# A residual added by DRAM to DRAM accumulating DMAs instead of by GpSimd inside attention

## What was changed

In the first three images attention no longer loads x: VectorE's row pass adds to acc as ScalarE wrote it, and acc is stored without x. GpSimd issues, for each of the four channel blocks, 16 DMAs that add a piece of 128 x 1,024 elements of x to the stored result, DRAM to DRAM: block 0 after each pair of groups in the projection of the next image, block 1 between its copies of k, blocks 2 and 3 after these. The last image adds x as before. The loop over images is unrolled in every engine's program, the feed order of the first three images has v alone, and the first x tiles, the weights and the first normalized parts of the next image are loaded and made during the last chunk.

```diff
...
-        FEEDS = [("v", 1, u) for u in range(NF)]
+        V_FEEDS = [("v", d, u) for d in (1, 0) for u in range(NF)]
+        X_FEEDS = [("v", 1, u) for u in range(NF)]
         for u in range(NF):
-            FEEDS += [("x", 0, u), ("v", 0, u)]
-        FEED_USES = [len(range(t, len(FEEDS), FEED)) for t in range(FEED)]
+            X_FEEDS += [("x", 0, u), ("v", 0, u)]
+        ROWS_BEGUN = V_FEEDS.index(("v", 0, 0)) + FEED + 1
+
+        def feeds(b):
+
+            return V_FEEDS if b < NB - 1 else X_FEEDS
+
+        def feed_uses(b, t):
+
+            return len(range(t, len(feeds(b)), FEED))
...
-            if NB > 1:
-                with eng.Fori(0, NB - 1) as b:
-                    body(b, True)
-            body(NB - 1, False)
+            for b in range(NB):
+                body(b, b < NB - 1)
...
+            def x_heads(b):
+                sp.dma_start(x_pair[0][:, :, 0:PIX], x_pix[b][:, :, 0:PIX]).then_inc(x_head, 16)
+                x_load(b, 0, 0)
+
+            def weights():
+                sp.dma_start(region_w[:], w_dram).then_inc(w_in, 16)
...
-                with sp.Fori(0, KC) as c:
+                def fill(c, turn):
                     m = b * KC + c
 
-                    for at, (kind, d, u) in enumerate(FEEDS):
-
+                    order = feeds(b)
+                    for at, (kind, d, u) in enumerate(order):
+
+                        if turn and at == ROWS_BEGUN:
+                            x_heads(b + 1)
                         t = at % FEED
                         ago = 0 if at >= FEED else 1
-                        kind0, d0, u0 = FEEDS[at - FEED] if not ago else FEEDS[t + (FEED_USES[t] - 1) * FEED]
+                        kind0, d0, u0 = order[at - FEED] if not ago else order[t + (feed_uses(b, t) - 1) * FEED]
                         last0 = u0 * PER + PER - 1
-                        if kind0 == "v":
+                        if ago and isinstance(c, int) and c == 0:
+                            pass
+                        elif kind0 == "v":
                             sp.wait_ge(att_done[last0 % S], step_done(m - ago, d0, last0))
                         else:
-                            sp.wait_ge(x_added, (m - ago + 1) * NG + last0 + 1)
+                            sp.wait_ge(x_added, (c - ago) * NG + last0 + 1)
                         rows = slice(u * FR, (u + 1) * FR)
                         if kind == "v":
                             if d == 0:
-                                src = v_rows_dram[bass.ds(c, 1), :, rows].rearrange("a w r n -> (a w) r n")
+                                src = v_rows_dram[lanes_at(c, 1), :, rows].rearrange("a w r n -> (a w) r n")
                             else:
-                                src = v_dram[:, bass.ds(c, 1), :, rows].rearrange("g a r w n -> g (a r) (w n)")
+                                src = v_dram[:, lanes_at(c, 1), :, rows].rearrange("g a r w n -> g (a r) (w n)")
                             sp.dma_start(v_feed[t].rearrange("p r t c -> p (r t c)"), src).then_inc(feed_in[t], 16)
                         else:
                             sp.dma_start(x_feed[t].rearrange("p (r w) -> p r w", r=FR),
                                          x_chunk[b][c][:, rows, :]).then_inc(feed_in[t], 16)
+
+                    if turn:
+                        for t in range(IN_W):
+                            kind, d, u = order[t + (feed_uses(b, t) - 1) * FEED]
+                            last = u * PER + PER - 1
+                            sp.wait_ge(att_done[last % S], step_done(m, d, last))
+                        weights()
+                        for s in range(S):
+                            sp.wait_ge(att_done[s], step_done(m, 0, NG - S + s))
+                        x_load(b + 1, 1, 1)
+
+                fill(0, False)
+                with sp.Fori(1, KC - 1 if more else KC) as c:
+                    fill(c, False)
+                if more:
+                    fill(KC - 1, True)
...
+                def residual(k, f):
+                    cut = lanes_at(f * PIECE, PIECE)
+                    pool.dma_start(out_rows[b - 1][k][:, cut], x_rows[b - 1][k][:, cut],
+                                   accum_op=ALU.add).then_inc(residual_in[k], 16)
+
+                def pair(j, q):
+                    for s in range(NS):
+                        group(j, q, s)
+                    if b > 0:
+                        residual(0, j * 2 + q)
+
+                group(0, 0, 1)
+                if b > 0:
+                    for s in range(S):
+                        pool.wait_ge(acc_out[s], STORED * b * KC + 16)
+                    residual(0, 0)
+                pair(0, 1)
                 with pool.Fori(1, NI // 2) as j:
                     for q in range(2):
-                        for s in range(NS):
-                            group(j, q, s)
+                        pair(j, q)
 
 
                 pool.wait_ge(qk_ready, (b + 1) * NG)
...
                     nc.gpsimd.tensor_copy(k_low_cols[n],
                                           k_low_pairs[:, :, n * UR // 2:(n + 1) * UR // 2, :].rearrange("p h j e -> p j h e")
                                           ).then_inc(k_low_ready, 1)
-
-                with pool.Fori(0, KC) as c:
-                    m = b * KC + c
+                    if b > 0:
+                        residual(1, n)
+                if b > 0:
+                    for k in range(2, KC):
+                        for f in range(UNITS):
+                            residual(k, f)
+
+                def chunk(c):
                     for s in range(S):
                         pool.wait_ge(bank_free[s], b * BANK_ALL + BANK_PROJ + BANK_SCORE + (c * 2 + 1) * NT + 1)
                     for u in range(NG):
                         if u % PER == 0:
-                            t = wait_feed(pool, m, "x", 0, u // PER)
+                            t = wait_feed(pool, b, c, "x", 0, u // PER)
                         part = acc[:, u * R:(u + 1) * R, :].rearrange("p r w -> p (r w)")
                         nc.gpsimd.tensor_tensor(part, part, x_feed[t][:, u % PER * PIX:(u % PER + 1) * PIX], ALU.add
                                                 ).then_inc(x_added, 1)
 
+                if not more:
+                    with pool.Fori(0, KC) as c:
+                        chunk(c)
+
             for s in range(NS):
                 pool.sem_inc(parts_ready[s], 1)
-            pool.sem_inc(x_added, NG)
             per_image(pool, image)
+            for k in range(KC):
+                pool.wait_ge(residual_in[k], 16 * UNITS * (NB - 1))
...
-                def chunk(c, stats):
+                def chunk(c, stats, turn=False):
                     m = b * KC + c
                     if stats:
                         stat_means(b + 1)
                         stat_moments(b + 1)
+                    if more:
+                        for s in range(S):
+                            dve.wait_ge(bank_free[s],
+                                        b * BANK_ALL + BANK_PROJ + BANK_SCORE + (c * 2 + 1) * NT + 1)
                     for u in range(NG):
                         s = u % S
-                        dve.wait_ge(x_added, (m + 1) * NG + u + 1)
+                        if not more:
+                            dve.wait_ge(x_added, c * NG + u + 1)
                         dve.wait_ge(att_done[s], step_done(m, 0, u))
                         part = acc[:, u * R:(u + 1) * R, :]
                         nc.vector.scalar_tensor_tensor(out=part, in0=bank4[:, s].rearrange("p (r n) -> p r n", r=R),
...
                                                        op0=ALU.mult, op1=ALU.add).then_inc(bank_free[s], 1)
                         if stats and u == NG // 2:
                             stat_variances(b + 1)
+                        if turn and u == NG // 2:
+                            head_parts(b + 1)
                     if stats:
                         stat_scales(b + 1)
 
                 chunk(0, more)
-                with dve.Fori(1, KC) as c:
+                with dve.Fori(1, KC - 1 if more else KC) as c:
                     chunk(c, False)
+                if more:
+                    chunk(KC - 1, False, True)
...
```

More of the change, by code:

```diff
@@ L236, in criss_cross_program @@
         x_added = sem("x_added")
+        residual_in = [sem(f"residual_in{k}") for k in range(KC)]
         pace = {e: sem(f"pace_{e}") for e in ("sp", "pool", "dve", "pe")}
@@ L262, in criss_cross_program @@
         out_chunk = out.rearrange("b (k p) h w -> b k p h w", p=P)
+        x_rows, out_rows = (a.rearrange("b (k p) h w -> b k p (h w)", p=P) for a in (x, out))
+        PIECE = H * W // UNITS
         by_row = (q_pair, k_high, k_low)
@@ L286, in per_image, with wait_feed @@
         def per_image(eng, body):
-            if NB > 1:
-                with eng.Fori(0, NB - 1) as b:
-                    body(b, True)
-            body(NB - 1, False)
+            for b in range(NB):
+                body(b, b < NB - 1)
```

(45 more changed lines are left out.)

## The computation

```python
def _criss_cross(q, k, v):            # b = 4, c = 512, h = w = 128
    e_row = einsum('bchw,bchi->bihw', q, k)
    e_col = einsum('bchw,bcjw->bjhw', q, k)      # diagonal set to -inf
    attn = softmax(concatenate([e_row, e_col], axis=1), axis=1)
    a_row, a_col = attn[:, :w], attn[:, w:]
    return einsum('bihw,bchi->bchw', a_row, v) + einsum('bjhw,bcjw->bchw', a_col, v)

n = group_norm(x)                     # 32 groups, no affine part
q, k, v = Wq n + bq, Wk n + bk, Wv n + bv        # 1x1 convolutions, 64, 64 and 512 channels
out = x + _criss_cross(q, k, v)                  # float32
```

## Baseline

| | us |
|---|---|
| median of 3 runs (3804.54 to 3809.37) | 3806.92 |
| the profiled execution's own time | 3810.45 |
| its span in the profile | 3808.7 |
| TensorE busy in matmuls | 2998.4 |
| GpSimd busy | 2213.2 |
| VectorE busy | 2048.2 |
| ScalarE busy | 1279.9 |
| DMA queue of the loads, share of 16 engines | 48.3% |
| DMA queue of the stores, share of 16 engines | 29.8% |

### Its profile

One profiled execution on the slowest core, in us unless ns is written; L12 is line 12 of the kernel. 1 busy time (PEld: TensorE's weight loads), 2 busy tenths in 40 slices (PEclk: granted clock), 3 DMA queues, 4 the chain that ended last, 5 costly groups with the idle time before them and its releaser, 6 DMA issues.

```text
span 3808.7 us, 75767 instructions
## 1 busy us (share of the span) xinstructions
PE 2998.4 (79%) x25884; PEld 1982.8 (52%) x25884; DVE 2048.2 (54%) x3144; ACT 1279.9 (34%) x3168; POOL 2213.2 (58%) x2068
## 2 busy tenths in 40 slices
PE   0799987666599997866669999685667999977666
PEld 0344446655544444766544444475664444466565
DVE  8666678322266668722246666862224555584222
ACT  0233337322233334732203333562221333364222
POOL 0699970444489995044459999214447999803444
PEclk9999998887799999888879999898788999988877
DMA  9798961899989893199998988149997777507999
GB/s 382 269 321 306 322 207 39 310 376 385 371 284 321 307 321 129 57 377 377 384 359 301 322 307 301 61 155 379 369 390 290 237 235 237 193 9 284 379 385 363
DMA packets 560309, 1085.57 MB, mean 285 GB/s; under 512 B 31648, under 2 KB 294816, under 8 KB 559520
## 3 DMA queue, kind: packets, MB, share of 16 engines
q1 hardware_dynamic: 190512, 680.59, 48.3%
q10 hardware_dynamic: 369648, 402.97, 29.8%
HBM read 678.71 MB, written 404.75 MB: 284 GB/s over the span
## 4 chain that ended last, share of the span: by engine, by line
PE 61%; DMA 21%; DVE 7%; POOL 4%; issue 3%; ACT 3%; SPq 0%; DVEq 0%; ACTq 0%; POOLq 0%
PE banks L493 55%; DMA feed_tiles<-v_rows_scratch 13%; POOL region_c L471 4%; DMA feed_tiles<-x_dram 3%; DVE region_b L962 3%; DMA out_dram<-region_c 2%; DMA region_a<-x_dram 2%; DVE region_c L980 2%; PE banks L518 2%; ACT region_c L783 1%; PE banks L580 1%; PE banks L581 1%; PE banks L612 1%; PE banks L578 1%; ACT region_c L769 1%
## 5 line engine op out<-in xcount | busy, mean ns | idle before, releaser
L493 PE MATMUL banks<-region_w,region_b 128*128 128x512 f16 x6144 | 1404.9, 379 | 4.7 <-issue 4.7
L471 POOL TENSOR_TENSOR region_c<-region_c,feed_tiles 128x512 f32<-128x512 f32 x352 | 437.4, 1266 | 1119.7 <-ACT region_c L783 941.7
L493 PEld LDWEIGHTS banks<-region_w,region_b 128*128 128x128 f16 x6144 | 595.5, 98 | 715.7 <-issue 35.7
L1056 DVE SCALAR_TENSOR_TENSOR region_c<-banks,region_c 128x512 f32<-128x512 f32 x512 | 353.1, 692 | 969.7 <-PE banks L493 572.5
L717 ACT ACTIVATE region_b<-banks 128x512 f16<-128x512 f32 x512 | 306.9, 599 | 816.2 <-PE banks L493 816.2
L932 DVE SCALAR_TENSOR_TENSOR region_b<-banks,region_b 128x512 f16<-128x512 f32 x512 | 352.6, 689 | 406.1 <-ACT region_b L717 402.0
L493 PE MATMUL banks<-region_b,region_w 128*128 128x128 f16 (+1 forms) x3840 | 510.6, 291 | 74.6 <-DVE region_b L897 43.9
L493 PE MATMUL banks<-region_a,feed_tiles 128*128 128x128 f16 x4224 | 352.2, 257 | 274.9 <-DMA feed_tiles<-v_rows_scratch 274.6
L493 PEld LDWEIGHTS banks<-region_a,feed_tiles 128*128 128x128 f16 x4224 | 317.4, 118 | 307.6 <-DMA feed_tiles<-v_rows_scratch 169.1
L493 PEld LDWEIGHTS banks<-region_b,region_w 128*128 128x128 f16 x3840 | 293.9, 101 | 264.8 <-issue 82.9
L783 ACT ACTIVATE region_c<-banks,vectors 128x512 f32<-128x512 f32 x512 | 339.9, 688 | 106.0 <-DMA out_dram<-region_c 73.8
(11 more groups left out here) (122 smaller groups left out, 4041.4 us busy)
## 6 DMA issues: line engine op xcount, KB each, us to landing
region_b<-x_dram SPq DMA_DIRECT2D x156, 1024.0 KB, 6.7
v_rows_scratch<-region_b ACTq DMA_DIRECT2D x128, 1024.0 KB, 5.6
v_scratch<-region_b ACTq DMA_DIRECT2D x128, 1024.0 KB, 8.0
out_dram<-region_c ACTq DMA_DIRECT2D x256, 512.0 KB, 6.7
feed_tiles<-x_dram SPq DMA_DIRECT2D x176, 512.0 KB, 8.4
feed_tiles<-v_rows_scratch SPq DMA_DIRECT2D x176, 512.0 KB, 8.7
feed_tiles<-v_scratch SPq DMA_DIRECT2D x160, 512.0 KB, 6.2
feed_tiles<-x_dram SPq DMA_DIRECT2D x64, 1024.0 KB, 7.3
```

The costliest lines, as they stand in the source:

```text
L471: nc.gpsimd.tensor_tensor(part, part, x_feed[t][:, u % PER * PIX:(u % PER + 1) * PIX], ALU.add).then_inc(x_added, 1)
L493: last = pe.matmul(dst, left[a](k), right[c](k), start=(at == 0), stop=(at == len(passes) - 1))
L1056: nc.vector.scalar_tensor_tensor(out=part, in0=bank4[:, s].rearrange("p (r n) -> p r n", r=R), scalar=ATT_DOWN, in1=part, op0=ALU.mult, op ...
```

## Measured

New time over old: 0.9695, so faster.

The median after is 3690.14 us (3686.93 to 3690.9, 4 runs), that of the kernel before beside it 3805.73 us. The ratio is 0.9695, with a 95% interval of 0.9683 to 0.9706: 115.6 us faster. The profiled execution has a span of 3687.9 us.

A forecast was written before the change was run, and what follows sets the result against it. The prediction took attention to be bound by DMA. From 3807 us it subtracted 270 us (240 in chunks, 30 at image boundaries) and added 135 us for accumulation, about 3672 us, with a range of 3540 to 3840 us.

The forecast's parts named there:

- Attention is bound by DMA bytes, not by GpSimd's adds: In attention: DMA is the bound, a chunk moving 33.6 MB at 376 GB/s, with a DMA share of 1.03.
- 20 us less per chunk, 240 us in twelve: Attention of the first three images: without loads of x each of 12 chunks gets 20 us shorter, 240 us in all.
- the 67 us of 25.2 MB at the old rate: Attention chunk without x: 25.2 MB at the unchanged 376 GB/s take 67 us.
- room for a hand-over: Between two attention chunks: the column pass still waits for the last store, about 7 us.
- 10 us back at each of three image boundaries: From attention to the next image: earlier heads and weights give back 10 us, three times, 30 us.
- Accumulation at half the rate, 188 GB/s: Added accumulation: 33.6 MB per image at an estimated 188 GB/s, so 178 us of all DMA engines.
- 25 us per image for the projection: Block 0 in the next image's projection: 45 us against about 42 us free, plus GpSimd's issues, cost 25 us per image.
- 20 us per image for scoring and spill: Blocks 1 to 3: 134 us against about 100 us free in scoring; spill and delayed loads and copies cost about 20 us.
- accumulation at a third of the rate and 3907 us: Rival: accumulation at 125 GB/s, 268 us per image against about 145 us free, giving 3907 us; chance of slower 0.20.

## Review

### Why the prediction was right in its total and wrong in half of its terms

The prediction was 3672 us, in 3540 to 3840 us; measured were 3690.14 us against 3805.73 us before. The main cause of the gain is that the loads of x left attention, which the DMA engines bound: with the accumulation taken out the kernel took 3535.57 us, 267.3 us less than before; with the loads of x put back there, unused, the first image's chunks stood 88.9 us apart, nearly as in the kernel before (89.3), instead of 64.8 us, and the kernel took 3785.1 us. The accumulation then gave back 151.7 of the 267.3 us, most of it in the attention of images 2 to 4 (39.1, 33.7 and 41.4 us), into which it ran on.

- Attention is bound by DMA bytes, not by GpSimd's adds: right. With the adds alone put back (neither accumulation nor loads of x) the chunks stood 71.6 us apart, with the loads alone 88.9 us. Without the bytes the adds would have been the next bound, 6.8 us above the 64.8 us without either.
- 20 us less per chunk, 240 us in twelve: too small. The stores moved from 89.3 to 63.5 us apart in the kernel after, 25.8 us. I had set the 67 us of 25.2 MB at the old rate and room for a hand-over on top; the rate over the chunk rose instead, from 376 to 396 GB/s.
- 10 us back at each of three image boundaries: this step failed. From the third chunk's store to the first projection matmul it was 99.8 us before (943.62 to 1043.42 us) and 83.6 us after (867.32 to 950.92 us), 16.2 us less, where a chunk alone gains 25.8. The boundary lost about 10 us. The chain of waits has three pieces there: the early loads of the next image's x stand among the last loads of v (with a wait of 18.75 us for v behind them), VectorE makes the normalized parts before it has finished its row pass (about 9.5 us), and the weights can come only when attention has left their buffer: the first matmul waited 8.23 us for them. No run took one of the three away. With the chunk's error this nearly cancels: 270 us expected, 267.3 us measured without accumulation.
- Accumulation at half the rate, 188 GB/s: right in size. The queue moved 100.68 MB in 15.4% of 3687.9 us, 177 GB/s of the DMA engines' own time, against 376 GB/s per chunk of attention before. The Trainium skill (Collectives: The Full Stack, section "The bandwidth ceiling: the fold count and why AG ≠ RS ≠ AR") says of collectives that a ReduceScatter gets half the rate of an AllGather because its add needs two source reads. The ratio here, 177 to 376, is near a half too. The second read, from which the half was taken, shows in no run: against the run without accumulation the profile's HBM counts rose by 100.7 MB read and 100.7 MB written.
- 25 us per image for the projection: this step failed; it cost nothing. The second image's projection ran 30 steps from group to group in 401.9 us before and after. An issue took 0.79 us and left GpSimd 0.28 us to spare before its next group, and a DMA share of 0.99 instead of 0.90 didn't slow TensorE. That holds for 512 KB pieces; with 1 MB pieces everywhere, this projection took 41 us longer.
- 20 us per image for scoring and spill: this step failed, and it is where the accumulation's cost lies. Against the run without accumulation, scoring took 14.6 to 18.6 us more and attention 39.1, 33.7 and 41.4 us more. I had let the accumulation drain at the engines' rate into the free time of scoring. In scoring it drained at 118 GB/s, with the DMA engines only 0.60 busy in a window there, while GpSimd stood in front of its issues, 536.5 us in the whole run. So it ran on into attention (99 GB/s over the whole drain), and in the last image, which the prediction didn't count at all, the adds of x stood behind the last issues, until 3359.43 us. With blocks 1 to 3 in half as many DMAs of twice the size and the same bytes, GpSimd stood 354.2 us, the share in that window was 0.89, the drain reached 154 GB/s, attention was as short as without accumulation, and the kernel took 3601.04 us. Why larger pieces drain faster stays open.
- A drain that is held up ahead of its issues was no rival of mine. The one named, accumulation at a third of the rate and 3907 us, had only the engines' rate in view.

The Trainium skill (DMA: Bandwidth & Descriptors, section "Anatomy of one DMA — SWDGE (gpsimd) path") gives a DMA of GpSimd's queue about 2.0 us besides its bytes at 436 GB/s; by that page an estimate for one DMA after the other is 1.45 times the throughput for 1 MB over 512 KB. The measured 154 over 118 GB/s is 1.30, with about two in flight here (in scoring of the kernel after a piece went out every 4.4 us and landed 8.0 us after its issue, by the median).

That the sum came out near is partly luck: too much charged to the projection (75 us expected, none measured) and too little charged to scoring and spill (60 us expected, about 150 measured) nearly cancelled, and so did the errors of the chunk and the boundary.

### What to carry to other kernels

When bytes are moved out of a stage that DMA bounds, ask not only whether the other stage has DMA time free, but also whether the issuing engine gets its DMAs out fast enough to use it, and what else stands behind those issues in its program. In this kernel the size of a DMA was best chosen by stage: large where the drain counted, small where a tight pipeline shared the engines. A step that is left as it was (here the last image) can be hit by the tail of work that was moved.

### What the runs showed of the hardware that was not expected

- Accumulating DMAs from GpSimd's queue were held up ahead of their issue while the DMA engines weren't full: in scoring they drained at 118 GB/s with 512 KB pieces and at 154 GB/s with 1 MB pieces, at DMA shares of 0.60 and 0.89 in the same window; by their queue's share of the whole run the engines moved them at 177 and 190 GB/s.
- At a DMA share of 0.99 a projection that keeps TensorE busy all the time lost nothing to 512 KB accumulations, but each of seven 1 MB accumulations there was followed, 35.4 us after its issue, by a stop of TensorE of about 3.56 us and a stretch of matmuls at 0.43 instead of 0.22 us; the granted clock behind the first stop was 0.50 instead of 1.00.
